# Routing and expert halves moved within VectorE's slots, one slot without a feed-forward tile, gathers spread over more slots, late probabilities turned in two banks

**Profile.** One profiled execution on the slowest core, in us unless ns is written; L12 is line 12 of the kernel. 1 busy time (PEld: TensorE's weight loads), 2 busy tenths in 40 slices (PEclk: granted clock), 3 DMA queues, 4 the chain that ended last, 5 costly groups with the idle time before them and its releaser, 6 DMA issues.

```text
span 802.9 us, 15524 instructions
## 1 busy us (share of the span) xinstructions
PE 721.2 (90%) x4618; PEld 646.5 (81%) x4618; DVE 664.4 (83%) x1740; ACT 593.2 (74%) x1462; POOL 504.2 (63%) x413
## 2 busy tenths in 40 slices
PE   4798859898888999999999999999999999998633
PEld 3787758787777999999999999999999998886532
DVE  7667998888887888898888888988888888888526
ACT  3456647776876889888888888888888888886410
POOL 3444445888874666666656667666666667997730
PEclk9899998999999999999999999999999999999955
DMA  9342212344326445644445445644555430111212
GB/s 304 127 153 85 82 53 72 116 138 142 110 79 206 134 148 152 190 141 132 147 139 172 145 150 151 186 130 143 144 170 143 149 102 8 29 38 54 68 50 78
DMA packets 62066, 99.60 MB, mean 124 GB/s; under 512 B 9840, under 2 KB 34464, under 8 KB 61984
## 3 DMA queue, kind: packets, MB, share of 16 engines
q1 hardware_dynamic: 58912, 90.22, 36.8%
q0 software_dynamic: 3072, 8.39, 3.2%
HBM read 72.12 MB, written 26.48 MB: 123 GB/s over the span
## 4 chain that ended last, share of the span: by engine, by line
PE 66%; DVE 11%; POOL 10%; issue 5%; ACT 4%; another core or an unknown queue 2%; DMA 1%; DVEq 0%; SPq 0%; ACTq 0%; POOLq 0%
PE u_acc L403 13%; PE qk_proj L403 13%; PE scores L403 12%; PE ffn L403 10%; PE out_acc L403 8%; PE probs_t L509 7%; POOL swapped L876 3%; POOL qk_lo L891 2%; POOL rot L884 2%; DVE acc L1228 2%; DVE acc L1171 1%; POOL xs_sorted L900 1%; PE ffn L590 1%; PE ffn L564 1%
## 5 line engine op out<-in xcount | busy, mean ns | idle before, releaser
L876 POOL TENSOR_TENSOR swapped<-swapped,sin_t 128x512 f32<-128x512 f32 x128 | 175.7, 1372 | 194.1 <-ACT swapped L725 193.8
L891 POOL TENSOR_TENSOR qk_lo<-rot,qk_hi 128x512 fp32r<-128x512 f32 x128 | 165.4, 1299 | 26.6 <-ACT qk_hi L734 24.9
L1148 DVE TENSOR_TENSOR pt_lo<-probs_t,pt_hi 128x512 fp32r<-128x512 f32 (+3 forms) x256 | 125.4, 490 | 65.8 <-ACT pt_hi L756 64.1
L756 ACT ACTIVATE pt_hi<-probs_t 128x512 fp32r<-128x512 f32 (+3 forms) x256 | 111.8, 437 | 70.8 <-PE probs_t L509 39.0
L745 ACT ACTIVATE probs<-scores,nbias 128x512 f32<-128x512 f32 (+3 forms) x256 | 134.9, 527 | 36.6 <-DVE nbias L1133 35.1
L725 ACT ACTIVATE swapped<-qk_proj 64x512 f32<-64x512 f32 x256 | 151.9, 593 | 7.1 <-PE qk_proj L403 2.6
L1133 DVE CUSTOM_DVE_ANT_0 scores<-scores,mask 128x512 f32<-128x512 f32 (+3 forms) x256 | 125.3, 490 | 24.0 <-remote 13.2
L509 PE MATMUL probs_t<-ident,probs 128*128 128x128 f32 x640 | 114.5, 277 | 26.1 <-DVE pt_lo L1148 24.3
L1171 DVE SCALAR_TENSOR_TENSOR acc<-out_acc,rsum,acc 128x256 f32<-128x256 f32 x256 | 111.1, 476 | 8.4 <-remote 3.9
L509 PEld LDWEIGHTS probs_t<-ident,probs 128*128 128x128 f32 x640 | 81.0, 142 | 45.2 <-DVE pt_lo L1148 30.3
L884 POOL TENSOR_TENSOR rot<-rot,swapped 128x512 f32<-128x512 f32 x64 | 82.4, 1288 | 19.3 <-DVE rot L1117 11.0
(11 more groups left out here) (173 smaller groups left out, 1836.1 us busy)
## 6 DMA issues: line engine op xcount, KB each, us to landing
wt<-expert_parts SPq DMA_DIRECT2D x39, 704.0 KB, 4.5
wt<-expert_parts SPq DMA_DIRECT2D x39, 512.0 KB, 4.2
raw_a<-in_attn SPq DMA_DIRECT2D x8, 768.0 KB
xs_sorted<-u_lo SPq DMA_DIRECT2D x3, 1664.0 KB, 7.0
xs<-xs_sorted SPq DMA_DIRECT2D x39, 128.0 KB, 3.6
ys_sorted<-ysb SPq DMA_DIRECT2D x39, 128.0 KB, 4.0
expert_parts<-split SPq DMA_DIRECT2D x8, 352.0 KB, 2.3
expert_parts<-raw_f SPq DMA_DIRECT2D x8, 352.0 KB
```

The lines of the kernel that those rows point to most:

```text
L756: ac.activation(pt_hi[:, PT_AT[j]:PT_AT[j] + n], pt_bank[:, 0:n], ACT.Copy).then_inc(pthi_ok, 1)
L876: pool.tensor_tensor(swapped[:, which, :], swapped[:, which, :], sin_t[:, :], ALU.mult).then_inc(sinm_ok[which], 1)
L891: pool.tensor_tensor(qk_lo[:, m % 2, which, :], rot[:, which, :], f32(qk_hi[:, m % 2, which, :]), ALU.subtract).then_inc(rlo_ok[which], 1)
L1148: ve.tensor_tensor(pt_lo[:, c], pt_bank[:, 0:n], f32(pt_hi[:, c]), ALU.subtract).then_inc(ptlo_ok, 1)
```

**Timings so far.**

- median of 3 runs: 805.72 us (805.53 to 807.64)
- the profiled execution: 804.73 us, span 802.9 us
- busy: TensorE, VectorE, ScalarE, GpSimd: 721.2, 664.4, 593.2, 504.2 us
- 100 to 120 us: TensorE, VectorE, GpSimd busy: 11.56, 19.32, 9.01 us of 20
- 160 to 240 us: TensorE, GpSimd busy: 72.34, 66.52 us of 80
- 240 to 280 us: TensorE busy: 36.16 us of 40
- 280 to 640 us: TensorE busy: 360.00 us of 360
- 680.5 to 734 us: a slot (no feed-forward tile), GpSimd busy in 9 us: about 8.9 us, 8.4 us
- 740 to 760, 760 to 780, 780 to 803 us: TensorE busy: 15.85, 4.67, 8.97 us

**Task.**

```python
xn = layernorm(x)
# attention
q = rope((xn @ wq).reshape(B, T, H, Dh))
k, v = split((xn @ w_down) @ w_up)            # k is rotated as q is
attn = softmax(where(causal, q @ k.T * Dh ** -0.5, -inf))
a = (attn @ v).reshape(B, T, H * Dh) @ wo
# experts
scores = sigmoid(xt @ gate_w.T)               # xt: the 2048 rows of xn
top_scores, top_idx = top_k(scores, 2)
top_scores = 2.5 * top_scores / (sum(top_scores) + 1e-20)
y = (silu(xt @ w1[e]) * (xt @ w3[e])) @ w2[e] # for each expert e
routed = sum over the 2 chosen of y * top_scores
shared = (silu(xt @ sw1) * (xt @ sw3)) @ sw2
out = x + a + routed + shared
```

**Change tried.** On VectorE the low halves of the expert weights are made at the start of the next slot instead of late in the slot, and the routing's operations, which lay in several places of slots 0 to 3, stand together in one place early in slots 0 to 4. GpSimd's second sine product of a head waits for VectorE's rotation of the same head. Slot 13 has no feed-forward tile, so that the sorted tiles run from slot 14 to 52. The gathers are two a slot in slots 54 to 60, then seven, seven and four, and those of slots 61 to 63 wait for the low halves of that slot's head. The gathered rows are added by groups of two row tiles (eight groups) at three places in slots 61 to 63. For heads from 54 on the transposes of the probabilities alternate between two PSUM banks, the second being the feed-forward bank.

```diff
+GROUPS = TT // 2
+PER_GROUP = 2 * TOP_K
 RTILES = (TOP_K * B * T + E * (P - 1)) // P
...
 F_AT = -3
-F_LAST = F_AT + FTILES - 1
+GAPS = (STILES - 3,)
+F_LAST = F_AT + FTILES - 1 + len(GAPS)
 UP = 2 * HID
...
         ld_w13, ld_w2 = sem("ld_w13"), sem("ld_w2")
-        st_zero, st_rows, ld_rows = sem("st_zero"), sem("st_rows"), [sem(f"ld_rows{b}") for b in range(B)]
+        st_zero, st_rows, ld_rows = sem("st_zero"), sem("st_rows"), [sem(f"ld_rows{g}") for g in range(GROUPS)]
         st_out = sem("st_out")
...
         def ffn_tile(s):
...
-            return s - F_AT if F_AT <= s <= F_LAST else None
+            return s - F_AT - sum(g < s for g in GAPS) if F_AT <= s <= F_LAST and s not in GAPS else None
...
         def routed(f):
...
-        LOGITS_AT, PICK_AT, PLACE_AT, GATHER_AT = -1, 0, 2, F_LAST + 2
+        LOGITS_AT, PICK_AT, PLACE_AT = -1, 0, 2
...
+        GATHERS = {54: 2, 55: 2, 56: 2, 57: 2, 58: 2, 59: 2, 60: 2, 61: 7, 62: 7, 63: 4}
+        EARLY, MIDDLE, END = range(3)
+        ADDS = {(61, EARLY): 0, (61, MIDDLE): 1, (61, END): 2, (62, EARLY): 3, (62, MIDDLE): 4, (62, END): 5,
+                (63, MIDDLE): 6, (63, END): 7}
+        def late(m):
+            return m > F_LAST + 1
+        def turn_bank(m, j):
+            return f_bank if late(m) and j % 2 else pt_bank
         def gather_steps(s):
-            n, last = 2 * (s - GATHER_AT), 2 * (61 - GATHER_AT)
-            return range(n, n + 2) if 0 <= n < last else range(last, TOP_K * TT) if s == 61 else ()
+            n = sum(m for at, m in GATHERS.items() if at < s)
+            return range(n, n + GATHERS.get(s, 0))
...
                     pe.wait_ge(xlo_ok, KD * B)
-                need(pe, ptlo_ok, 4 * m + j)
+                if late(m) and (j or late(m - 1)):
+                    if not late(m - 1) and j == 1:
+                        pe.wait_ge(yev_ok, RTILES)
+                    pe.wait_ge(ptlo_ok, 4 * m + j - 1)
+                else:
+                    need(pe, ptlo_ok, 4 * m + j)
                 for i in range(j, NT):
                     a = PR_AT[i] + j * P
-                    last = pe.transpose(pt_bank[:, (i - j) * P:(i - j + 1) * P], probs[:, m % 2, a:a + P],
+                    last = pe.transpose(turn_bank(m, j)[:, (i - j) * P:(i - j + 1) * P], probs[:, m % 2, a:a + P],
                                         ident[:, :])
...
                 n = T - j * P
-                ac.activation(pt_hi[:, PT_AT[j]:PT_AT[j] + n], pt_bank[:, 0:n], ACT.Copy).then_inc(pthi_ok, 1)
+                ac.activation(pt_hi[:, PT_AT[j]:PT_AT[j] + n], turn_bank(m, j)[:, 0:n], ACT.Copy).then_inc(pthi_ok, 1)
...
                 pool.wait_ge(swap_ok, 2 * m + which + 1)
+                if which == 1:
+                    pool.wait_ge(rot_ok[0], m + 1)
                 pool.tensor_tensor(swapped[:, which, :], swapped[:, which, :], sin_t[:, :],
...
-            def gather(n):
+            def gather(n, head, j):
...
                     pool.wait_ge(y_ok, FTILES)
+                if head > SLOTS - LEAD:
+                    pool.wait_ge(ptlo_ok, 4 * head + 1 + 4 * j // GATHERS[head])
                 pool.indirect_dma_start(out=xn[:, t, :] if k == 0 else back[t], out_offset=None, in_=ys_d,
                                         in_offset=bass.IndirectOffsetOnAxis(ap=place[:, k, t:t + 1], axis=0)
-                                        ).then_inc(ld_rows[t // NT], 16)
+                                        ).then_inc(ld_rows[n // PER_GROUP], 16)
...
                     scatter(n)
-                for n in gather_steps(s):
-                    gather(n)
+                for j, n in enumerate(gather_steps(s)):
+                    gather(n, s, j)
                 if s == -LEAD + 1:
...
                 c = slice(PT_AT[j], PT_AT[j] + n)
-                ve.tensor_tensor(pt_lo[:, c], pt_bank[:, 0:n], f32(pt_hi[:, c]), ALU.subtract).then_inc(ptlo_ok, 1)
+                ve.tensor_tensor(pt_lo[:, c], turn_bank(m, j)[:, 0:n], f32(pt_hi[:, c]), ALU.subtract).then_inc(ptlo_ok, 1)
...
-            def add_routed(b):
-                ve.wait_ge(ld_rows[b], 16 * NT * TOP_K)
+            def add_routed(g):
+                ve.wait_ge(ld_rows[g], 16 * PER_GROUP)
                 need(ve, add_ok, steps["adds"])
                 for k in range(TOP_K):
-                    for i in range(NT):
-                        t = NT * b + i
+                    for i in range(2):
+                        t = 2 * g + i
                         of = xn[:, t, :] if k == 0 else back[t]
...
                                                 op0=ALU.mult, op1=ALU.add).then_inc(yadd_ok, 1)
-                steps["back"] += NT * TOP_K
+                steps["back"] += PER_GROUP
+            def add_group(s, at):
+                if (s, at) in ADDS:
+                    add_routed(ADDS[s, at])
...
                 add_head(s - 1, 1)
+                for n in part_steps(s - 1):
+                    expert_parts(n)
+                add_group(s, EARLY)
                 sorted_parts(f)
+                if s == PICK_AT:
+                    route_scores()
+                    route_best(0)
+                    route_pick(0)
+                if s == PICK_AT + 1:
+                    route_best(1)
+                    route_pick(1)
+                if s == PLACE_AT:
+                    place_counts()
+                    place_tiles()
+                if s == PLACE_AT + 1:
+                    place_starts()
+                    place_rows()
+                if s == PLACE_AT + 2:
+                    place_owners()
+                    route_weights()
                 pt_parts(s, 3)
...
                 rotate(s + 3, 0)
-                if s == PICK_AT:
-                    route_scores()
-                    route_best(0)
-                if s == PICK_AT + 1:
-                    route_pick(1)
-                if s == PLACE_AT:
-                    place_counts()
-                if s == PLACE_AT + 1:
-                    place_owners()
                 cos_product(s + 3, 1)
...
                 u_parts(s)
+                add_group(s, MIDDLE)
                 if r == 3:
                     m_parts(q + 1, q % 2, out_bank[0][:, :, :].rearrange("p n d -> p (n d)"))
-                if s == PICK_AT:
-                    route_pick(0)
                 if s == PICK_AT + 1:
                     copy_ranks()
-                if s == PLACE_AT:
-                    place_tiles()
                 invert_sums(s + 1)
...
                 pt_parts(s + 1, 1)
-                for n in part_steps(s):
-                    expert_parts(n)
-                if s == PICK_AT:
-                    route_best(1)
-                if s == PICK_AT + 1:
-                    route_weights()
-                if s == PLACE_AT:
-                    place_starts()
                 add_head(s, 0)
...
                     route_sums()
-                if s == PLACE_AT:
-                    place_rows()
                 if b is not None:
...
                         normalised(b + 1)
-                if s in (59, 62, 63, 64):
-                    add_routed({59: 0, 62: 1, 63: 2, 64: 3}[s])
+                add_group(s, END)
```

**Forecast.** VectorE was taken to bound the routing, GpSimd the scatters, TensorE the steady slots, GpSimd and the adds the end. Gains of 5 + 3 + 3.5 + 18, less 2.5, made 27 us: 779 us, range 768 to 790.

**After the run.** Change in run time: -3.4%.

| | before | changed |
|---|---|---|
| median | 805.70 us (805.53 to 807.64) | 778.95 us (778.16 to 779.83) |
| ratio | | 0.9657 (95%: 0.9639 to 0.9674) |
| the profiled execution | span 802.9 us | 778.16 us, span 776.4 us |
| busy: TensorE, VectorE, ScalarE, GpSimd | 721.2, 664.4, 593.2, 504.2 us | 716.8, 644.8, 589.7, 494.7 us |

The kernel is 26.8 us faster. To see where, both traces are cut at the same work: the start of ScalarE's copy of a head's weighted sum into u_hi, one for each of the 64 heads.

A forecast was written before the change was run, and what follows sets the result against it.

The forecast's parts named there:

- Routing: Roughly 65 to 125 us: gathering routing where GpSimd waits, and holding its sine product behind the rotation, returns about 5 us.
- The scatter slots: The eight scatter slots stay bound by GpSimd at about 12 us and give nothing.
- The slot without a tile: At the first sorted tile it hides a store and a weight load, 2.07 and 4.54 us: 3 us gained.
- The steady slots: Slots with TensorE at 100% do not move.
- The add of batch 0 in slot 59: In the tail this add, 2.39 us and more, opens a gap of about 3.5 us, which goes.
- Slots 61 to 63: Bound by GpSimd and the adds, they take about 36 us instead of 54, second bank included: 18 us gained.
- the sixteen back-to-back gathers: In the tail they go with a ScalarE wait of 13.71 us that ends as the last one is issued.
- Waits that move: Deduction of 2.5 us from the summed gains for waits that only move.
- The way to the other side: One-block routing delays TensorE, paced gathers still hold ScalarE and VectorE, rotation wait stretches GpSimd: about 809 us; slower 0.03.

**Why the prediction came out, and which of its steps did not.**

The main cause of the 26.8 us is the tail: the new gather schedule with its waits, the adds in eight groups and the second bank, put alone into the kernel before, gave 17.0 us (ratio 0.9789, 0.9761 to 0.9817). What each of the three gave was not measured apart. The rest, about 10 us, comes ahead of the tail; by the traces it is gained while the routing is computed and at the slot without a tile, and a part is lost again where the rows are scattered. Stretches are named below by heads, from the start of ScalarE's copy of one head's weighted sum to that of another's.

The prediction said 779 us and 778.95 were measured, and that closeness is partly luck. Its terms were 5 us for the routing, nothing for the scatters, 3 for the slot without a tile, 3.5 for slot 59, 18 for slots 61 to 63, less 2.5. In the traces they are 9.3, a loss of 2.3, 3.5, 4.7 and 12.6, less 1.3: too little was expected early and in slot 59, too much in the tail, and these errors cancel.

- **Routing, 5 us predicted.** The reason holds: VectorE's 42 routing operations take about 11 us instead of 18, and with the routing back in its old places they take about 19 us. The gain was sized too small: at head 3 the changed kernel is 9.3 us ahead (11.6 us less in heads 0 to 3, after 2.3 us lost ahead of head 0). Besides the routing's 7 us, VectorE was at 19.32 busy of 20 us there, so that what it was spared came off the slots, and TensorE's idle time between 100 and 120 us shrank from 8.4 to 4.1 us. Putting the routing back cost 3.3 us by the ratio and 8.5 us in heads 0 to 3 of one trace, so the exact share stays open. Holding GpSimd's sine product behind the rotation belongs to it: without that wait the kernel took 6.5 us more (ratio 0.9738 against 0.9657). What the traces show agrees with two pages of the Trainium skill. GPSIMD Engine Reference, Specifications, says that GpSimd shares its SBUF interfaces with VectorE, with contention when a VectorE instruction has two SBUF inputs or runs in a 2-port mode. SBUF — State Buffer, "A bandwidth-pool intuition that's wrong (but worth ruling out)", says of GpSimd and a VectorE operation in a 2-port mode that one blocks the other wholly. Here the 128x120 copy of 0.21 us took 1.31 us and ended with GpSimd's product; in which mode it ran no run here shows.
- **The scatter slots, nothing predicted.** This step missed: heads 3 to 12 lost 2.3 us in the traces. The low halves of the expert weights had been moved onto the scatters; the scatter beside a half took 1.42 us and the next one 1.10 instead of 0.96. From the first scatter's start to the last's the changed kernel took 93.3 us, the kernel before 90.2, and the changed kernel with the halves back late in their slot 90.8. Those slots had been called bound by GpSimd, and a longer scatter lengthened them at once. In the time of the whole kernel the halves' new place does not show (ratio 0.9629 with them put back, 0.9595 to 0.9664, against 0.9657).
- **The slot without a tile, 3 us predicted.** Heads 12 to 14 take 5.2 us less, and the wait of TensorE for the expert weights is gone: 2.7 us in the kernel before, 2.5 with the tail's change alone, none here. As the last sorted tile now runs a slot later, heads 51 to 53 give 1.7 us back; 3.5 us remain, near the term. No run left this slot's change out alone.
- **The steady slots, 0 predicted.** 394.68 and 394.66 us from head 14 to 51: right.
- **The add of batch 0 in slot 59, 3.5 us predicted.** Heads 59 to 60 take 9.11 us instead of 13.83, 4.7 us.
- **Slots 61 to 63, 36 us instead of 54 predicted.** From head 60 on the gain is 12.6 us, not 18. The step that failed: the wait of ScalarE was taken to go with the sixteen back-to-back gathers, so that only the issue of eighteen gathers, the adds and the store were counted. But 9.01 us of 13.71 stayed, and 6.90 us of VectorE's 11.82. With the gathers of slots 61 to 63 left out the wait was gone and the kernel 8.1 us faster (ratio 0.9557, 0.9527 to 0.9587), so it is the gathers that hold the others up, and spreading them over three slots still left thirteen (two of slot 60, seven of 61, four of 62) issued with hardly a pause. With the gathers of slots 61 to 63 not waiting for the low halves of their head the kernel took 3.5 us more (ratio 0.9701, 0.9674 to 0.9728). Of the 12.6 us, 7.8 lie between heads 61 and 62, where the wait is, and 5.0 behind head 63, where fewer adds of gathered rows are left.
- **Waits that move, 2.5 us.** The wait for the rotation stretches GpSimd's slots with two gathers from 8.9 to 9.1 us, 1.3 us over heads 53 to 59. Without the wait that stretch took 53.3 us, near the 53.4 of before.

The way to the other side that was named had three parts. The gathers holding the engines and the wait for the rotation stretching GpSimd's slots do exist; all the late gathers together cost 8.1 us and the wait 1.3, and both were no match for the gains. Of the third, routing in one block that keeps TensorE waiting, the traces show at most the 2.3 us lost ahead of head 0.

What holds ScalarE and VectorE is not settled. In the changed kernel both held instructions wait in the program for signals of TensorE alone, whose matmuls stand earlier in the trace: the transposes for ScalarE's copy began at 744.05 us and took 0.63, and the copy began at 751.05, so an estimated 6.4 of its 9.01 us lie behind the end of what it waits for. The loading of instructions does not explain it: from 738 us to the end the DMA packets of that trace are those of the data queues alone. With the gathers not waiting for the low halves the first hold ended (752.01 us) while the gathers went on to 761.5, so it is not simply their last one that ends it.

**What to carry over.**

Look for small VectorE operations that take several times their usual length, and see which GpSimd instruction ends with them: moving them to where GpSimd waits, and making GpSimd wait, took about 7 us off such operations here, and the kernel was 9.3 us ahead at head 3. Before moving work off one collision look at what stands in the new place: the halves left one and met the scatters. A train of indirect DMAs has a price beyond its issue time; compare with a kernel that leaves it out before deciding how far to spread it.

**What the runs showed of the hardware.**

- Beside trains of thirteen or more gathers (13, 18 and 20 of them) with hardly a pause, ScalarE and VectorE were held for 4 to 14 us at instructions that wait for TensorE's signals; trains of four scatters, and two gathers a slot, showed no such hold. All kernels with the long train had it, the one without it did not.
- VectorE operations that read PSUM beside SBUF were not stretched by GpSimd, while one with two SBUF inputs was. In the timelines of the changed kernel:

```profile
91.24 0.69 DVE L1177 TENSOR_TENSOR pt_lo<-probs_t,pt_hi 128x512 fp32r<-128x512 f32 x1
91.84 0.68 DVE L1185 TENSOR_TENSOR u_lo<-u_acc,u_hi 128x512 fp32r<-128x512 f32 x1
...
91.19 1.30 POOL L910 TENSOR_TENSOR rot<-rot,swapped 128x512 f32<-128x512 f32 x1
```

  Both lie inside GpSimd's sum (91.19 to 92.49 us) and take their 0.69 and 0.68 us. All 64 of these 128x512 subtractions into u_lo took 0.68 to 0.69 us in that trace, 60 of them inside GpSimd's arithmetic. The 128x512 sum of the rotation, with both inputs in SBUF, took 0.68 to 0.69 us there, where GpSimd waits for it, and up to 1.56 us in the kernel before.
- The collision works both ways: beside a 0.88 us subtraction of VectorE out of SBUF a scatter's issue took 1.42 us, and 0.96 where the subtraction had been moved away.
